# Four-layer image block: second score half, guards and low parts in another place of the step, q moved by ScalarE's queue

**Trace summary.** How to read it: one execution, slowest core, us unless ns; L and a number is a source line. 1 busy time by engine, 2 the same in 40 slices (tenths; PEclk the granted TensorE clock), 3 DMA queues, 4 the chain that set the end, 5 groups by cost and what they waited for, 6 DMA issues and landing times. The chain is left out here.

```text
span 373.6 us, 9075 instructions
## 1 busy us (share of the span) xinstructions
PE 259.9 (70%) x3546; PEld 193.8 (52%) x3546; DVE 198.6 (53%) x494; ACT 150.5 (40%) x358; POOL 113.4 (30%) x66
## 2 busy tenths in 40 slices
PE   0064465878779888785979897988798777737252
PEld 0043253757466757563847676665767455524021
DVE  6235544375636757664656576675567664541110
ACT  2243526263716473636263655546362514220000
POOL 9833003223231432323232415142323325051010
PEclk9999969698969999999899999999899998975555
DMA  5450515053475576665566676758666666432602
GB/s 140 123 201 15 114 21 124 13 123 84 105 174 115 158 159 159 154 163 124 145 149 165 153 164 176 169 136 175 165 148 160 152 170 158 110 107 50 155 32 67
DMA packets 57469, 48.34 MB, mean 129 GB/s; under 512 B 22100, under 2 KB 50644, under 8 KB 57300
## 3 DMA queue, kind: packets, MB, share of 16 engines
q1 hardware_dynamic: 57428, 47.77, 51.6%
HBM read 35.50 MB, written 12.12 MB: 127 GB/s over the span
## 5 line engine op out<-in xcount | busy, mean ns | idle before, releaser
L821 POOL TENSOR_TENSOR p_lo<-p,p_hi 128x1024 f16<-128x1024 f32 x16 | 37.3, 2330 | 168.5 <-ACT p_hi L693 168.5
L373 PE MATMUL bank<-stack,conv_w 128*32 128x256 f32 x768 | 54.5, 422 | 21.0 <-DMA stack<-xn_scratch 21.0
L400 PE MATMUL bank<-k_stack,q_spread 96*128 96x64 f16 x512 | 40.7, 202 | 36.8 <-issue 33.5
L400 PEld LDWEIGHTS bank<-k_stack,q_spread 96*128 96x128 f16 x512 | 38.2, 104 | 43.1 <-issue 42.5
L588 DVE TENSOR_REDUCE neg_max<-bank 128x16 f16<-128x1024 f32 x32 | 39.1, 1221 | 12.4 <-PE bank L403 12.4
L373 PEld LDWEIGHTS bank<-stack,conv_w 128*32 128x32 f32 x768 | 23.1, 117 | 39.1 <-DMA stack<-xn_scratch 23.8
L817 POOL TENSOR_TENSOR p_lo<-p,p_hi 128x1024 f16<-128x1024 f32 x16 | 34.0, 2125 | 24.4 <-DVE xn L564 24.4
L403 PE MATMUL bank<-mirror,bias 128*128 128x64 f16 x512 | 40.8, 202 | 0.0
L403 PEld LDWEIGHTS bank<-mirror,bias 128*128 128x128 f16 x512 | 37.7, 104 | 2.2 <-issue 0.8
L725 ACT ACTIVATE k_exp<-bank,neg_kmax 128x256 f32<-128x256 f32 x16 | 7.6, 474 | 77.0 <-DVE neg_kmax L621 77.0
L697 ACT ACTIVATE squared<-x_all 128x256 f32<-128x256 f32 x48 | 19.9, 415 | 42.6 <-DVE x_all L661 40.3
(11 more groups left out here) (91 smaller groups left out, 548.6 us busy)
## 6 DMA issues: line engine op xcount, KB each, us to landing
stack<-xn_scratch SPq DMA_DIRECT2D x96, 161.0 KB, 3.5
q_spread<-q_scratch SPq DMA_DIRECT2D x48, 256.0 KB, 4.3
xn_scratch<-xn SPq DMA_DIRECT2D x32, 162.0 KB, 2.1
k_stack<-k_scratch SPq DMA_DIRECT2D x48, 64.0 KB, 1.9
k_scratch<-k_split SPq DMA_DIRECT2D x16, 128.0 KB, 2.6
q_scratch<-q_split SPq DMA_DIRECT2D x16, 128.0 KB, 2.8
out_ct<-out_sb SPq DMA_DIRECT2D x16, 128.0 KB, 1.8
x_all<-in_x SPq DMA_DIRECT2D x1, 1024.0 KB, 13.1
```

The lines of the kernel that those rows point to most:

```text
L373: mm = pe.matmul(dst[QC * g:QC * (g + 1)], weights[:, dy, g, :], stack[:, g, dy:dy + SIDE, 0:SIDE], start=(dy == 0), stop=(dy == TAP - 1))
L400: pe.matmul(s_b[c][:, at:at + WS], q_spread[0:STACK, buf, g, w, 2 * r:2 * r + 2, :].rearrange("p r i -> p (r i)"), k_stack[0:STACK, buf, g ...
L821: pool.tensor_tensor(p_lo[:, 0, :], p[:, 0, :], p_hi[:, 0, :], ALU.subtract).then_inc(ev["plo0"], 1)
```

**Timings so far.**

| | before |
|---|---|
| time, median of 2 | 377.24 us |
| profiled execution, its time | 375.43 us |
| profiled execution, its span | 373.6 us |
| TensorE busy | 259.9 us (70%) |
| VectorE busy | 198.6 us (53%) |
| ScalarE busy | 150.5 us (40%) |
| GpSimd busy | 113.4 us (30%) |
| 16 DMA queues, packet time of q1 | 51.6% |
| mean granted TensorE clock | 0.899 |

**Task.**

```python
# x: (16 images, 16, 16, 128 channels), float32
x = x + L0(_gn(x))   # linear attention, 8 heads of 16: softmax over k's pixels, context k v^T, times q, out projection
x = x + L1(_gn(x))   # window attention, 16 heads of 8, windows of 8x8, relative bias and shift mask, softmax
x = x + L2(_gn(x))   # 3x3 convolution in 8 groups, bias, relu
x = x + L3(_gn(x))   # 3x3 convolution in 32 groups

def _gn(v, G=32, eps=1e-05):
    g = v.reshape(B_, H_, W_, G, C_ // G)
    m = jnp.mean(g, axis=(1, 2, 4), keepdims=True)
    s = jnp.var(g, axis=(1, 2, 4), keepdims=True)
    return ((g - m) / jnp.sqrt(s + eps)).reshape(v.shape)
```

**Patch.** The stacks are cleared by GpSimd after the first xn instead of before everything, through float32 views; only p_lo is cleared first. The means and squares of the norm are read from PSUM, with one copy of the means in SBUF. The second half of the scores of an image, its exponentials and both low parts move from the end of the step into the next step; the first guard half moves behind the q/k projection, and VectorE takes the low parts of q and k between the two maxima. q's store and its three loads are issued by ScalarE. In steps from 16 on, the first convolution comes after the window output.

```diff
-            sp.wait_ge(s_setup_pool, STACKS_SET)
+            sp.wait_ge(s_setup_pool, 1)
...
-                    for c, part ...: sp.dma_start(stack[...], src)      # load_q, and the store of q before it
+    (ScalarE)   if st.on(WQK):                       # behind k_tok, v_tok
+                    act.wait_ge(ev["qklo"], st.this(WQK))
+                    wait(act, s_q_stack, 16 * COPIES * st.last(WQK))
+                    act.dma_start(diagonal, q_split[:]...).then_inc(s_q_nat, 16)
...
+                if st.on(WQK):                       # behind lin_all
+                    act.wait_ge(s_q_nat, 16 * st.this(WQK))
+                    wait(act, ev["sb1"], st.this(WQK) - 2)
+                    load_q(q_spread[:, st.image(WQK) % 2])
...
     (ScalarE, start of the step, behind input_moments)
+                if st.on(WPV):
+                    softmax_exp(st, 1, WPV)
...
     (TensorE)
+                if st.on(WPV) and st.tail():
+                    pe.wait_ge(ev["max1"], st.this(WPV))
+                    scores(1, st.image(WPV) % 2).then_inc(ev["sb1"], 1)
                 if st.on(CV3):
                     conv(c3_psum, conv3_w, stack3).then_inc(ev["c3p"], 1)
-                if st.on(WSM):
-                    ...
-                    guard_scores(0, buf).then_inc(ev["g0"], 1)
+                if st.on(WPV) and not st.tail():
+                    pe.wait_ge(ev["max1"], st.this(WPV))
+                    scores(1, st.image(WPV) % 2).then_inc(ev["sb1"], 1)
...
                     pe.matmul(k_psum, win_w[:, C:2 * C], xn1[:], start=True, stop=True).then_inc(ev["qkp"], 1)
                 if st.on(WSM):
+                    ...
+                    guard_scores(0, buf).then_inc(ev["g0"], 1)
                     wait(pe, ev["exp1"], st.last(WSM))
                     guard_scores(1, buf).then_inc(ev["g1"], 1)
...
-                if st.on(CV2):
+                if st.on(CV2) and not st.tail():
...
-                if st.on(WSM):
-                    scores(1, buf).then_inc(ev["sb1"], 1)
+                if st.on(CV2) and st.tail():
+                    conv(c2_psum, conv2_w, stack2).then_inc(ev["c2p"], 1)
...
     (VectorE)
-                dve.tensor_tensor(group_mom[:].rearrange("p s m -> p (s m)"), norm_psum, c_("zero_eps"),
-                                  ALU.add).then_inc(e["gm"], 1)
+                mean, square = (norm_psum.rearrange("p (s m) -> p s m", m=2)[:, :, m] for m in range(2))
+                dve.tensor_copy(group_mean[:], mean).then_inc(e["gm"], 1)
-                dve.tensor_tensor(mean_sq[:], group_mom[:, :, 0], group_mom[:, :, 0], ALU.mult).then_inc(e["sq"], 1)
+                dve.tensor_tensor(mean_sq[:], mean, group_mean[:], ALU.mult).then_inc(e["sq"], 1)
...
                     row_maxima(st, 0)
-                    row_maxima(st, 1)
                 if st.on(WQK):
                     ...                               # low parts of q and k
+                if st.on(WSM):
+                    row_maxima(st, 1)
...
     (GpSimd)
-            pool.memset(p_lo[:], 0.0).then_inc(s_setup_pool, 1)
-            pool.wait_ge(s_setup_pool, 1)
-            for t in (k_stack, q_spread, stack2, stack3):
-                pool.memset(t[STACK:], 0.0).then_inc(s_setup_pool, 1)
+            pool.memset(p_lo[:].bitcast(F32), 0.0).then_inc(s_setup_pool, 1)
...
                 if st.first(LIN):
-                    pool.wait_ge(batch_ev["rstd"], 1)
+                    stacks()
...
                     for i, stage in NORMS:
                         if st.on(stage):
                             pool.wait_ge(gn_ev[i]["xn"], st.this(stage))
-                    ... p_lo[:, 1, :]
-                if st.on(WSM):
-                    ... p_lo[:, 0, :]
+                    low_part(st, 0)
+                    low_part(st, 1)
```

More of the change, by code:

```diff
@@ L60 @@
 QGROUP = QC * QROW + QH * WS
-CONSTS = [("ident", C), ("group_avg", C), ("zero_eps", 2 * 4), ("head_block", C), ("head_of_quad", QH),
+CONSTS = [("ident", C), ("group_avg", C), ("head_block", C), ("head_of_quad", QH),
           ("mirror", WS), ("twice_ident", WS), ("own_head", 2), ("mask", NW * WS)]
@@ L106, in build @@
         moments = sb("moments", [C, 4, 2])
-        group_mom = sb("group_mom", [C, 4, 2])
+        group_mean = sb("group_mean", [C, 4])
         summed = sb("summed", [C, PIX])
@@ L231, in on, with tail @@
                 return 0 <= self.t - stage < IMAGES
+            def tail(self):
+                return self.t >= IMAGES
             def first(self, stage):
@@ L290, in _ @@
             load_x(3)
-            sp.wait_ge(s_setup_dve, 2)
+            sp.wait_ge(s_setup_dve, 3)
             def load_shifts(i, stack, padded):
@@ L304, in load_k @@
                     sp.dma_start(stack[QC * c:QC * (c + 1)], by_quadrant[part]).then_inc(s_k_stack, 16)
[L306 to L311, removed]
             def step(st):
@@ L343, in step @@
                     sp.dma_start(k_dram, k_split[:]).then_inc(s_k_nat, 16)
[L344 to L349, removed]
                     sp.wait_ge(s_k_nat, 16 * st.this(WQK))
@@ L352, in step @@
                     load_k(k_stack[:, buf])
-                    sp.wait_ge(s_q_nat, 16 * st.this(WQK))
-                    load_q(q_spread[:, buf])
             for t in range(STEPS):
@@ L422, in step @@
                             pe.wait_ge(gn_ev[i]["mom"], st.this(stage))
-                    wait(pe, batch_ev["gm"], st.t)
+                    wait(pe, batch_ev["ve"], st.t)
                     wait(pe, ev["ls"], st.last(LIN))
@@ L458, in step @@
                 if st.on(WSM):
+                    buf = st.image(WSM) % 2
+                    if st.first(WSM):
+                        pe.wait_ge(s_setup_pool, STACKS_SET)
+                        pe.wait_ge(s_tables, 3)
+                        pe.wait_ge(s_bias_hi, NW)
+                        pe.wait_ge(s_bias_lo[VECTOR], 2)
+                        pe.wait_ge(s_bias_lo[GPSIMD], 2)
+                    pe.wait_ge(s_k_stack, 16 * COPIES * st.this(WSM))
+                    pe.wait_ge(s_q_stack, 16 * COPIES * st.this(WSM))
+                    wait(pe, ev["exp0"], st.last(WSM))
+                    guard_scores(0, buf).then_inc(ev["g0"], 1)
                     wait(pe, ev["exp1"], st.last(WSM))
@@ L525, in step @@
                     mm.then_inc(ev["op"], 1)
-                if st.on(WSM):
-                    scores(1, buf).then_inc(ev["sb1"], 1)
+                if st.on(CV2) and st.tail():
+                    pe.wait_ge(s_stack[2], 16 * TAP * st.this(CV2))
+                    wait(pe, ev["outs"], st.t - CV3 + 1)
+                    conv(c2_psum, conv2_w, stack2).then_inc(ev["c2p"], 1)
             for t in range(STEPS):
@@ L549, in gn_variances @@
                 dve.wait_ge(e["gp"], n)
-                dve.tensor_tensor(group_mom[:].rearrange("p s m -> p (s m)"), norm_psum, c_("zero_eps"),
-                                  ALU.add).then_inc(e["gm"], 1)
+                mean, square = (norm_psum.rearrange("p (s m) -> p s m", m=2)[:, :, m] for m in range(2))
+                dve.tensor_copy(group_mean[:], mean).then_inc(e["gm"], 1)
                 dve.wait_ge(e["gm"], n)
-                dve.tensor_tensor(mean_sq[:], group_mom[:, :, 0], group_mom[:, :, 0], ALU.mult).then_inc(e["sq"], 1)
+                dve.tensor_tensor(mean_sq[:], mean, group_mean[:], ALU.mult).then_inc(e["sq"], 1)
                 dve.wait_ge(e["sq"], n)
                 wait(dve, e["rstd"], n - 1)
-                dve.tensor_tensor(var_eps[:], group_mom[:, :, 1], mean_sq[:], ALU.subtract).then_inc(e["ve"], 1)
+                dve.scalar_tensor_tensor(var_eps[:], square, GN_EPS, mean_sq[:], ALU.add,
+                                         ALU.subtract).then_inc(e["ve"], 1)
             def gn_apply(st, i, stage, reader, count):
@@ L563, in gn_apply @@
                     src = src.rearrange("p (y b x) -> p y b x", y=SIDE, b=2)
-                dve.tensor_scalar(xn[i], rows(src) if i >= 2 else src, group_mom[:, i, 0:1], rstd[:, i:i + 1],
+                dve.tensor_scalar(xn[i], rows(src) if i >= 2 else src, group_mean[:, i:i + 1], rstd[:, i:i + 1],
                                   ALU.subtract, ALU.mult).then_inc(gn_ev[i]["xn"], 1)
@@ L677, in step @@
                                              accum_out=moments[:, 2, 1:2]).then_inc(gn_ev[2]["mom"], 1)
+                if st.on(CV2) and st.tail():
+                    dve.wait_ge(ev["c2p"], st.this(CV2))
+                    x3 = image(st.image(CV2))
+                    dve.scalar_tensor_tensor(x3, c2_psum, 0.0, x3, ALU.max, ALU.add,
+                                             accum_out=moments[:, 3, 0:1]).then_inc(ev["x3"], 1)
             for t in range(STEPS):
@@ L685, in _, with softmax_exp @@
             act.wait_ge(s_setup_dve, 1)
[L687 to L691, removed]
+            def softmax_exp(st, wx, stage):
+                act.wait_ge(ev[f"sb{wx}"], st.this(stage))
+                wait(act, ev[f"plo{wx}"], st.last(stage))
```

(46 more changed lines are left out.)

**Forecast.** It took a serial start and a repeated step of about 17.7 us per image as the bounds. 377.2 - 7.5 + 6 - 2 = 373.7, set a little lower for possibly cheaper ScalarE issuing: 372.5 us, range 362 to 381.

**Effect.** Run time went up by 2.7%.

The changed kernel is slower: 385.1 us (median of 11 runs, 381.32 to 388.51) against 377.22 us (median of 10), a ratio of 1.027 with a 95% interval of 1.0202 to 1.0337. The profiled execution took 384.31 us with a span of 382.5 us; the span before was 373.6 us, so 8.9 us are to be found. Some executions of every kernel run over 1.5% longer than its fastest; the ratios here leave those out, the medians keep them.

A forecast was written before the change was run, and what follows sets the result against it.

The forecast's parts named there:

- The start: Kernel start: clearing stacks after the first rstd brings xn some 10 us earlier and the exponential of k earlier; 7.5 us saved.
- The end of the full step: End of each step: low part behind the norms saves 0.9 us, ScalarE issuing q's loads costs 1.1; net 0.2 worse.
- The middle of the full step: Middle of each step: both guard halves follow the projections, less late loads that no longer matter; 0.3 us worse per step.
- The sum of the 13 steps: Full steps: net losses at the end and middle of each step, over 13 steps, give 6 us back.
- The tail: Last steps: the window output no longer waits behind a 2.8 us convolution; 2 us saved.

**Why the prediction was wrong.**

**The outcome and its main cause.** The kernel became 2.7% slower (385.1 us against 377.2). The largest cost is that ScalarE, and not SyncE, issues q's loads, right ahead of the exponentials. With q's store and loads back on SyncE the profiled span fell from 382.5 to 365.0 us and the ratio to the kernel before from 1.027 to 0.991 (368.3 us against 373.9 in the same series); the 13 steps in the middle, from the fourth to the 17th rstd, shrank from 238.3 to 223.7 us. With the loads still on ScalarE but behind the squares that the norm average waits for, the ratio is 0.993; so most of the cost comes from the place of the issuing and not from the second queue. The second cause is the convolution that was moved behind the window output in the last steps: put back alone it shortened the profiled span by 6.1 us, and with q on SyncE as well the kernel took 361.4 us (ratio 0.958). The forecast had priced the first cause nearly right and given the second the wrong sign. The clearest gain of the change is in the start: the late clearing alone brought the kernel before from 373.9 to 364.9 us.

**The start, forecast 7.5 us saved: held.** The first rstd came at 7.10 us instead of 16.72, the fourth 8.7 us earlier (9.5 us with the late clearing alone). The first rstd was bound by GpSimd's list and not by data: in the trace before it starts at 16.72 us with no wait in front of it, right behind the clearing.

**The end of the full step, forecast 0.9 us saved by moving the low part against 1.1 us lost to the issuing: the sizes held, where the loss falls was incomplete.** Over the 13 steps the stretch from the issue of the row of maxima to the next rstd took 9.18 us on average before, 8.15 us with q on SyncE, and 8.82 us with q on ScalarE. So 1.0 us was gained and 0.7 us lost again to the issuing. Another 0.45 us a step is lost in the stretch that follows, from rstd to the issue of the row (9.51 us on average against 9.06 with q on SyncE). Together the issuing cost 1.1 us a step, as forecast, but only part of it as a delay of the squares. The rest lies in steps with the lower clock: there the following stretch took some 10.0 us, at the full clock 8.7 us. With q on ScalarE (TensorE waited 1.84 us for the squares in a full-clock step) five of the 13 steps had such stretches. With q on SyncE (1.24 us) the last ten steps took 16.8 to 17.0 us at a granted clock of 1.00. That the longer wait brings the lower clock about is not shown: with the loads behind the squares the wait was 1.21 us, and one step still ran at 0.91.

The 1.20 us of the small product mean_sq fell to 0.16 us once no GpSimd instruction ran beside it and one of its operands came from PSUM; both changed at once and no run separates them. In "SBUF — State Buffer", section "SBUF: two separate sides", the Trainium skill states that a VectorE instruction with two SBUF inputs and a GpSimd instruction that reads SBUF exclude each other on a shared port pair for a whole instruction. The trace before agrees: the product, whose two inputs came from group_mom in SBUF, ended at 193.81 us, 0.02 us after GpSimd's low part, which reads p and p_hi there. (The forecast compared it with 0.16 us at the start, and cited the row of var_eps for that; the product's own row has the same 0.16 us.)

**The middle of the full step, forecast 0.3 us lost because both guard halves now follow the projections: near, but as a balance whose two sides were not sized, and its cause not shown.** Over the 13 steps the stretch from rstd to the issue of the row of maxima took 8.71 us on average before, 9.51 us after, and 9.06 us with q on SyncE. So 0.35 us are lost apart from the issuing. The forecast set the maxima, which now come later, against late loads that no longer hold up the projection, and measured neither. The trace shows both kinds: before, the stretch took anything from 7.4 to 11.8 us; after, it took 8.7 us in the steps at the full clock. With guards and maxima put back the ratio was 1.0155 (0.9995 to 1.0314), and the stretch took 9.52 us in a profiled execution that was the longest of four. That decides nothing.

**The sum of the 13 steps, forecast 6 us lost, measured 5.8.** It is a gain of 8.8 us (232.5 to 223.7 us, q on SyncE) and a loss of 14.6 us to the issuing, where the forecast's terms make a gain of 7.8 and a loss of 14.3 us. Such a close agreement is in part luck: against the kernel before with only its start changed (229.9 us for the same steps) the gain is 6.1 us and not 8.8, and the steps of these two kernels are in the same order, so profiles of one order differ by 2.7 us.

**The tail (all behind the 17th rstd), forecast 2 us saved because the window output no longer waits behind a 2.8 us convolution: this is the step that failed.** The tail took 88.6 us instead of 76.8, a loss of 11.8 us. The forecast looked at one step, the last with window output, where the convolution did stand ahead of it. Even there nothing was saved: before, the window output started 10.6 us behind the rstd of its step; after the change 11.5 us behind it, since it had to wait for its own input, and 2.79 us of convolution then followed. In the step before that one, the convolution had filled part of TensorE's wait for the row of maxima. Moved behind the window output it left a wait of 4.64 us in place of 1.03, after which scores, window output and convolution all ran at 1.2 GHz (2.79 us instead of 1.50 for the convolution) and in series. With the convolution back in its place the four steps from the 17th rstd on took 67.6 us instead of 74.0; before they took 62.2. Of the remainder 4.3 us stay with q on SyncE as well and were not isolated by a run. What the trace shows is that in the last steps the second score half now runs ahead of the second convolution, VectorE waits for that convolution before it writes xn, and the row of maxima is issued 8.8 us after rstd instead of 7.2. The forecast put nothing down for that.

**The range.** 362 to 381 us missed 385.1. With the tail as it was measured, the sum as written (377.2 - 7.5 + 6 + 11.8) comes to 387.5 us, so the tail alone carries the miss.

**What to carry to other kernels.**

While ScalarE issues a DMA it starts nothing that stands behind it in its list: it sat idle for 1.16 us beside three issues of some 0.43 us each. In front of what the next step waits for, they cost 1.1 us a step on average; behind it they cost next to nothing in two steps of 16.94 and 17.04 us at the full clock. In "DMA: Bandwidth & Descriptors", section "Issuing engines are not separate DMA queues", the Trainium skill says that starting DMAs on several engines at once only saves the time on a sequencer that it takes to start them. The runs do not speak against it: with the second queue in use the ratio was 0.993 (0.9859 to 0.9999), without it 0.991 (0.9862 to 0.9966). Here the time was saved on SyncE and spent on ScalarE, where the next step waited for it. Before work is moved out of the way of something, look at every step that has it and ask which wait it was filling: here the convolution, moved out of such a wait, cost 6.4 us in the last four steps.

**What the runs showed that was not expected.**

- With q on SyncE nine steps in a row took 16.94 to 16.97 us; with its loads on ScalarE ahead of the exponentials the same steps went between 17.5 and 18.8 us or more. A wait that was 0.6 us longer at the full clock came with 1.1 us more per step on average.
- Before the change the 13 steps took anything from 16.3 to 20.5 us (mean 17.9 us). At their settled 16.94 us, the steps with q on SyncE are 0.6 us longer than the shortest step before and 0.9 us shorter than its mean.
- The start alone was worth more than the whole change with q on SyncE: 364.9 against 368.3 us in the same series.
- Float32 views halved GpSimd's clearing of q_spread: 3.51 us for 32x4096 float32 against 6.92 us for 32x8192 float16, the same bytes.
